# Two expert layers: sorting through memory replaced by a gather ahead of each slot and an accumulating write after it

### What is the reference?

```python
x = x + _L0_attn_a_ref(_layernorm(x), ...)      # RWKV
x = x + _L0_ffn_ref(_layernorm(x), ...)         # experts, a
x = x + _L0_attn_b_ref(_layernorm(x), ...)      # Mamba
x = x + _L0_ffn_ref(_layernorm(x), ...)         # experts, b

def _L0_ffn_ref(x, gate_w, w1, w2, w3):         # E = 8, TOP_K = 2, D = 512, M = 1792
    x_flat = x.reshape(-1, d)                   # 2048 tokens
    router_probs = jax.nn.softmax(x_flat @ gate_w, axis=-1)
    topk_w, topk_idx = jax.lax.top_k(router_probs, TOP_K)
    topk_w = topk_w / jnp.sum(topk_w, axis=-1, keepdims=True)
    idx_flat = topk_idx.reshape(-1)
    sort_idx = jnp.argsort(idx_flat)
    x_rep_sort = jnp.take(x_flat, sort_idx // TOP_K, axis=0)
    group_sizes = jnp.bincount(idx_flat, length=E).astype(jnp.int32)
    h = jax.lax.ragged_dot(x_rep_sort, w1, group_sizes)
    h = jax.nn.silu(h) * jax.lax.ragged_dot(x_rep_sort, w3, group_sizes)
    out_sort = jax.lax.ragged_dot(h, w2, group_sizes)
    out_rep = jnp.take(out_sort, jnp.argsort(sort_idx), axis=0).reshape(-1, TOP_K, d)
    return jnp.einsum('tkd,tk->td', out_rep, topk_w).reshape(b, s, d)
```

### What was edited?

The route no longer scatters rows. VectorE makes, for each choice, a one-hot of its place within its unit of 128 rows and a one-hot of its unit (39 units) times the token's number and the share; 32 products on TensorE give, for each place of the sorted order, the token that stands there and its share. The normalized tokens are stored in token order (`rows`).

In the expert phase GpSimd gathers the rows of slot s+1 at the start of slot s with an indirect DMA for each 128 rows, then (layer a) splits six of the 132 chunks, then waits for the result of slot s. The result is multiplied by the share when VectorE drains it (ScalarE drained it before), and added to x in memory by an indirect DMA with `compute_op=add`. The rows of the results (`ys`) are free for the next slot once these have landed. In layer b x is copied to the output after the last slot but one, and the last slot's rows are summed on the core and written over it. The combine is gone.

```diff
@@ moe_route, gpsimd
-            pool.wait_ge(s_pos, 1)
-            for k in range(2):
-                for n in range(TILES):
-                    pool.indirect_dma_start(
-                        out=sorted_x[:, :], out_offset=bass.IndirectOffsetOnAxis(ap=pos[:, k, n:n + 1], axis=0),
-                        in_=h[:, n, :], in_offset=None).then_inc(s_sc, 16)
-            pool.wait_ge(s_sc, 16 * 2 * TILES)
@@ moe_route, vector
+            step(dve.tensor_tensor(out=reached[:, :, :, :].rearrange("p k n u -> p (k n) u"),
+                                   in0=bounds[:, :].unsqueeze(1).to_broadcast([P, 2 * TILES, U + 1]),
+                                   in1=bc(posf[:, :, :].rearrange("p k n -> p (k n)"), [P, 2 * TILES, U + 1]),
+                                   op=ALU.is_le))
+            step(dve.tensor_reduce(unit[:, :, :].rearrange("p k n -> p (k n)"),
+                                   reached[:, :, :, 1:U + 1].rearrange("p k n u -> p (k n) u"), AX_X, ALU.add))
...
+            for k in range(2):
+                dve.tensor_tensor(out=at_lane[:, k, :, :], in0=lanes[:, :].unsqueeze(1).to_broadcast([P, TILES, P]),
+                                  in1=bc(place[:, k, :], [P, TILES, P]), op=ALU.is_equal).then_inc(s_lane, 1)
+                step(dve.tensor_tensor(out=reached[:, k, :, 0:U], in0=reached[:, k, :, 0:U],
+                                       in1=reached[:, k, :, 1:U + 1], op=ALU.subtract))
+                for m, value in enumerate((token[:, :], share[:, :, k])):
+                    dve.tensor_tensor(out=units_of[:, k, :, m, :], in0=reached[:, k, :, 0:U],
+                                      in1=bc(value, [P, TILES, U]), op=ALU.mult).then_inc(s_units, 1)
...
@@ moe_route, tensor
+            for k in range(2):
+                pe.wait_ge(s_lane, k + 1)
+                pe.wait_ge(s_units, 2 * k + 2)
+                for n in range(TILES):
+                    last = pe.matmul(B.bank(key)[:, 0:2 * U], at_lane[:, k, n, :],
+                                     units_of[:, k, n, :, :].rearrange("p m u -> p (m u)"),
+                                     start=k == 0 and n == 0, stop=k == 1 and n == TILES - 1)
@@ moe_experts, sync
+            sp.wait_ge(s_free, SLOTS)
+            if out is not None:
+                sp.dma_start(out.rearrange("(p n) c -> p (n c)", p=P), x[0:TOK, :].rearrange("(p n) c -> p (n c)", p=P)
+                             ).then_inc(s_out, 16)
@@ moe_experts, gpsimd
+            def gather(s, i, kind):
+                known(take, s, i, kind).then_inc(s_take, 1)
+                pool.wait_ge(s_take, s + 1)
...
+                for t in range(kind):
+                    pool.indirect_dma_start(
+                        out=xs[:, t, :], out_offset=None, in_=rows[:, :],
+                        in_offset=bass.IndirectOffsetOnAxis(ap=take[:, t:t + 1], axis=0)).then_inc(s_x[t], 16)
+            def add(s, i, kind):
+                give_to(s, i, kind)
+                for t in reversed(range(kind)):
+                    pool.wait_ge(s_y[t], s + 1)
+                    pool.sem_inc(s_go, 1)
+                    pool.indirect_dma_start(
+                        out=x[:, :], out_offset=bass.IndirectOffsetOnAxis(ap=give[:, t:t + 1], axis=0),
+                        in_=ys[:, t, :], in_offset=None, compute_op=ALU.add).then_inc(s_add[t], 16)
+                for t in range(kind):
+                    pool.wait_ge(s_add[t], 16 * s + 16)
+                pool.sem_inc(s_free, 1)
+            def slot(s, i, kind, later, first=False, last=False):
+                if later:
+                    pool.wait_ge(s_first, 2)
+                    pool.wait_ge(T.filled(("x", 1)), T.last(s, ("x", 1)))
+                    for t in range(kind):
+                        pool.wait_ge(s_x[t], 16 * s + 16)
+                    gather(s + 1, i + 1 if later == kind else 0, later)
+                    if split:
+                        for k in range(TIMES):
+                            split_later(s * TIMES + k, not (last and k == TIMES - 1), not (first and k == 0))
+                    add(s, i, kind)
...
-                split_later(0, True, False)
-                with pool.Fori(1, count // BUFS - 1) as t:
-                    split_later(t, True)
-                split_later(count // BUFS - 1, False)
@@ moe_experts, scalar
-                act.wait_ge(s_st, 16 * s + 16)
-                for t in reversed(range(kind)):
-                    key = ("y", t)
-                    act.wait_ge(Y.filled(key), Y.after(s, key))
-                    act.activation(ys[:, t, :], Y.bank(key)[:, :], ACT.Copy).then_inc(Y.drained(key), 1)
...
@@ moe_experts, vector, at the end of a slot
+                dve.wait_ge(s_free, s + 1)
+                for t in reversed(range(kind)):
+                    key = ("y", t)
+                    dve.wait_ge(Y.filled(key), Y.after(s, key))
+                    dve.tensor_tensor(out=ys[:, t, :], in0=Y.bank(key)[:, :],
+                                      in1=share[:, bass.ds(unit(s, i, kind, t), 1)].to_broadcast([P, D]), op=ALU.mult
+                                      ).then_inc(Y.drained(key), 1)
...
@@ moe_experts, tensor, before the next slot's rows are turned
-                        pe.wait_ge(s_x, 16 * s + 32)
+                        for t in range(later):
+                            pe.wait_ge(s_x[t], 16 * s + 32)
...
-def moe_combine(nc, x_in, x_out, sorted_y, pos, share, name):
```

More of the change, by code:

```diff
@@ L791 @@
 SORTED = FULL * SLOT + SINGLES * P
+UNITS_SORTED = SORTED // P
 UNITS = TOK // P
@@ L805, in moe_layout, with moe @@
     return {"gate": by_row(a["ffn_gate_w"]), "experts": experts}
-def moe(nc, con, x_in, x_out, w, sorted_x, sorted_y, tag, fill, split=None):
+def moe(nc, con, x, w, rows, tag, split=None, out=None):
     with ExitStack() as ctx:
@@ L815, in keep, with moe_route @@
             return ctx.enter_context(nc.sbuf_tensor(f"moe_{tag}_{name}", shape, dt))
-        pos = keep("pos", [P, 2, TILES], I32)
-        share = keep("share", [P, TILES, 2])
+        row = keep("row", [P, UNITS_SORTED], I32)
+        share = keep("share", [P, UNITS_SORTED])
         wrow = keep("wrow", [1, FULL + SINGLES], I32)
[L819 to L824, removed]
+        moe_route(nc, con, x, w, rows, row, share, wrow, "route_" + tag)
+        moe_experts(nc, con, w, rows, x, out, row, share, wrow, "experts_" + tag, split)
+def moe_route(nc, con, x_in, w, rows, row, row_share, wrow, name):
     ph = Phase(nc, name)
@@ L832, in moe_route @@
     jobs += [("logits", SEQS - 1)]
-    jobs += [("within", 0), ("tile", 0)]
+    jobs += [("within", 0), ("tile", 0), ("rows", 0)]
     B = Banks(ph, "psum", jobs, 8)
@@ L875, in moe_route @@
     ones8 = sb("ones8", [P, E])
+    U = UNITS_SORTED
+    share = sb("share", [P, TILES, 2])
+    bounds = sb("bounds", [P, U + 1])
+    lane = sb("lane", [P, U])
+    lanes = sb("lanes", [P, P])
+    token = sb("token", [P, TILES])
+    unit = sb("unit", [P, 2, TILES])
+    place = sb("place", [P, 2, TILES])
+    reached = sb("reached", [P, 2, TILES, U + 1])
+    units_of = sb("units_of", [P, 2, TILES, 2, U])
+    at_lane = sb("at_lane", [P, 2, TILES, P])
+    none = sb("none", [P, U])
+    rowf = sb("rowf", [P, U])
     s_x = [sem(f"x_loaded{g}") for g in range(SEQS)]
@@ L880, in moe_route @@
     s_z = sem("zeros_made")
-    s_fill = sem("sorted_rows_zeroed")
+    s_fill = sem("padding_rows_zeroed")
     s_stats = sem("stats_ready")
@@ L888, in moe_route @@
     s_ch = sem("choice_ready")
-    s_pos = sem("positions_ready")
-    s_sc = sem("rows_scattered")
+    s_units = sem("units_ready")
+    s_lane = sem("lanes_ready")
+    s_hst = sem("h_stored")
     ph.begin()
@@ L900, in _ @@
             sp.dma_start(gate[:, :, :], w["gate"]).then_inc(s_g, 16)
[L901 to L905, removed]
+            sp.wait_ge(s_z, 1)
+            for t in (rows, x_in):
+                sp.dma_start(t[TOK:TOK + P, :], zero[:, :]).then_inc(s_fill, 16)
+            for g in range(SEQS):
+                sp.wait_ge(s_h, NT * g + NT)
+                sp.dma_start(rows[g * SEQ:(g + 1) * SEQ, :].rearrange("(n p) c -> p n c", p=P),
+                             h[:, NT * g:NT * g + NT, :]).then_inc(s_hst, 16)
+            sp.wait_ge(s_fill, 32)
+            sp.wait_ge(s_hst, 16 * SEQS)
         @block.gpsimd
@@ L916, in _ @@
                       allow_small_or_imprecise_dtypes=True).then_inc(s_c, 1)
-            if fill:
-                pool.wait_ge(s_fill, 16 * (SORTED // P + 1))
-            pool.wait_ge(s_pos, 1)
-            for k in range(2):
-                for n in range(TILES):
-                    pool.indirect_dma_start(
-                        out=sorted_x[:, :], out_offset=bass.IndirectOffsetOnAxis(ap=pos[:, k, n:n + 1], axis=0),
-                        in_=h[:, n, :], in_offset=None).then_inc(s_sc, 16)
-            pool.wait_ge(s_sc, 16 * 2 * TILES)
+            pool.iota(bounds[:, :], [[P, U + 1]], base=0, channel_multiplier=0,
```

(145 more changed lines are left out.)

### What does the profiler show before the change?

How to read it: one execution, slowest core, us unless ns; L and a number is a source line. 1 busy time by engine, 2 the same in 40 slices (tenths; PEclk the granted TensorE clock), 3 DMA queues, 4 the chain that set the end, 5 groups by cost and what they waited for, 6 DMA issues and landing times. The chain is left out here.

```text
span 5565.5 us, 88481 instructions
## 1 busy us (share of the span) xinstructions
PE 4999.8 (90%) x29416; PEld 4222.6 (76%) x29416; DVE 3737.1 (67%) x4814; ACT 2854.6 (51%) x4703; POOL 1079.1 (19%) x955
## 2 busy tenths in 40 slices
PE   7888964999999994599999999999984999999995
PEld 3554454999999884478888888888864999999984
DVE  3665563888876686468777878777863655665686
ACT  1111212555555573366666666666642555555574
POOL 1221025888860002010101010101102000000002
PEclk9999986999999997699999999999985999999998
DMA  1000026888885587555554555454523455445487
GB/s 67 23 0 23 15 84 239 335 350 354 327 331 211 199 316 272 186 170 170 185 185 169 170 195 172 166 202 163 176 92 153 189 197 229 180 183 228 193 330 277
DMA packets 336315, 1072.50 MB, mean 193 GB/s; under 512 B 35856, under 2 KB 53648, under 8 KB 334576
## 3 DMA queue, kind: packets, MB, share of 16 engines
q1 hardware_dynamic: 285712, 913.73, 44.3%
q0 software_dynamic: 39808, 137.39, 6.3%
q10 hardware_dynamic: 10720, 20.45, 0.9%
HBM read 928.83 MB, written 142.61 MB: 193 GB/s over the span
## 5 line engine op out<-in xcount | busy, mean ns | idle before, releaser
L1351 DVE TENSOR_TENSOR experts_a_wlo<-experts_a_raw,experts_a_whi 128x1024 fp32r<-128x1024 f32 x483 | 714.4, 1486 | 188.3 <-ACT experts_a_whi L1296 177.7
L1351 DVE TENSOR_TENSOR experts_b_wlo<-experts_b_raw,experts_b_whi 128x1024 fp32r<-128x1024 f32 x483 | 588.5, 1225 | 251.7 <-ACT experts_b_whi L1296 239.6
L1296 ACT ACTIVATE experts_a_whi<-experts_a_raw 128x1024 fp32r<-128x1024 f32 x483 | 508.0, 1056 | 205.0 <-PE experts_a_down_bank L1413 110.1
L1296 ACT ACTIVATE experts_b_whi<-experts_b_raw 128x1024 fp32r<-128x1024 f32 x483 | 508.0, 1056 | 202.0 <-PE experts_b_down_bank L1413 109.9
L1411 PE MATMUL experts_a_up_bank<-experts_a_xhi,experts_a_whi 128*128 128x256 f32 x1792 | 509.0, 284 | 8.6 <-DVE experts_a_wlo L1351 8.4
L1411 PE MATMUL experts_b_up_bank<-experts_b_xhi,experts_b_whi 128*128 128x256 f32 x1792 | 508.0, 283 | 3.0 <-DVE experts_b_wlo L1351 3.0
L1412 PE MATMUL experts_b_up_bank<-experts_b_xlo,experts_b_whi 128*128 128x256 f32 x1792 | 507.9, 283 | 0.0
L1413 PE MATMUL experts_b_up_bank<-experts_b_xhi,experts_b_wlo 128*128 128x256 f32 x1792 | 507.8, 283 | 0.0
L1412 PE MATMUL experts_a_up_bank<-experts_a_xlo,experts_a_whi 128*128 128x256 f32 x1792 | 507.7, 283 | 0.0
L1413 PE MATMUL experts_a_up_bank<-experts_a_xhi,experts_a_wlo 128*128 128x256 f32 x1792 | 507.7, 283 | 0.0
L2185 DVE SCALAR_TENSOR_TENSOR groups_xc<-groups_proj_bank,groups_cvec,groups_xc 128x511 f32<-128x511 f32 (+2 forms) x576 | 427.9, 747 | 38.2 <-ACT groups_xc L2070 16.5
(11 more groups left out here) (427 smaller groups left out, 12629.7 us busy)
## 6 DMA issues: line engine op xcount, KB each, us to landing
experts_a_raw<-in_experts SPq DMA_DIRECT2D x483, 512.0 KB, 14.8
experts_b_raw<-in_experts SPq DMA_DIRECT2D x483, 512.0 KB, 12.8
groups_wp<-wsplit SPq DMA_DIRECT2D x320, 512.0 KB, 3.7
wsplit<-experts_a_wtwo POOLq DMA_DIRECT2D x132, 512.0 KB, 6.8
groups_L<-cum_rows SPq DMA_DIRECT2D x128, 512.0 KB, 3.7
groups_wo<-wsplit SPq DMA_DIRECT2D x128, 512.0 KB, 5.5
experts_a_wraw<-in_wall POOLq DMA_DIRECT2D x132, 256.0 KB, 7.5
sorted_x<-route_a_zero SPq DMA_DIRECT2D x40, 256.0 KB, 5.2
```

Source lines behind the costliest of these rows:

```text
L1296: act.activation(whi[r][:, :], raw[c][:, :], ACT.Copy).then_inc(s_hi[r], 1)
L1351: return dve.tensor_tensor(out=out, in0=whole, in1=hi.bitcast(F32), op=ALU.subtract)
```

### What were the times without the change?

| what | value |
|---|---|
| median of 3 runs | 5553.48 us (5549.44 to 5576.91) |
| profiled execution | 5567.04 us, its span 5565.5 us |
| mean granted clock of TensorE | 0.945 |
| busy: TensorE / VectorE / ScalarE / GpSimd | 90% / 67% / 51% / 19% |
| VectorE, 128x1024 subtraction of the weight split (L1351), 483 in each layer | 1486 ns in a, 1225 ns in b |
| DMA, moved over the span | 1072.50 MB, 193 GB/s |

### What did the forecast say?

In the expert phases TensorE was taken to bound the kernel, with unoverlapped work around them. 5553 less 85 (combine) less 44 (scatter) plus 25 (GpSimd in layer a's small slots) gave 5449 us, range 5410 to 5495.

### Faster or slower?

The kernel now needs 1.4% less time.

The changed kernel took 5478.68 us (median of four runs, 5472.90 to 5485.77) against 5554.15 us (5549.44 to 5576.91): a ratio of 0.9864, 95% interval 0.9844 to 0.9885. That is a gain of 75 us: the time lies inside the forecast range, and the gain is 29 us short of the forecast 104.

What follows compares the result with a forecast made beforehand.

Steps and rivals of the forecast that it cites:

- The combine goes: End of both expert layers: gathers of 54 us (b) and 50 us (a) give way to about 10 us each; gain about 85.
- The copy of the output: Layer b, last slot: the copy of the output should hide in that slot.
- The scatter goes: Before each layer's experts: 48 us until rows can be loaded gives way to cheaper work; gain about 2 x 22 us.
- GpSimd's share of a small slot costs 25 us: Layer a's small slots: GpSimd's turn of about 41 us outlasts their 34 us, so rows come late; 25 us charged.
- VectorE's extra 39 drains stay hidden: Expert phases: the 39 drains added to VectorE cost no time.
- The feared landing of 30 us: Layer a: accumulating writes landing in 30 us, not 5, cost some 245 us, kernel near 5670; slower by over 0.5%: 0.07.

### Why was the prediction right, and where 30 us of it went?

The forecast was 5449 us (5410 to 5495); the kernel took 5478.68. The gain of 75 us is the removal of two serial pieces from each expert layer, less what layer a's small slots give back. (A slot is one pass through an expert's weights: 16 large ones of 256 rows in each layer, then 7 small ones of 128.)

- *The combine goes, about 85 us* (the gathers that bring each token's two results back, less the last slot's own write). Right: the stretch from layer a's last result to Mamba's first work fell from 64.7 to 23.9 us, that from layer b's last result to the end from 57.2 to 12.3 us, together 86 us. The copy of the output landed in 15.6 us within the last slot, as forecast.
- *The scatter goes, 2 x 22 us* (the indirect writes that sorted the rows in memory, less what replaces them). Right in sum: 27.0 us in layer a, 19.2 us in layer b.
- *GpSimd's share of a small slot costs 25 us.* This is the term that failed. Layer a's seven small slots grew by 54.7 us together, its large ones by 4.6. With 54.7 in place of 25 the forecast's sum gives 5479 us. The prediction priced only GpSimd's turn (gather, six splits of weight chunks, accumulating write and its landing): at 41 us a turn, against 34 us a slot, rows come late. The turn was 45.6 us, partly because an accumulating write took about 9 us to land in these slots, not 5. But the rows were never late in the changed kernel: they landed some 11 us before TensorE turned them (8.5 in the last slot). The cause is another: **the pacing moved 36 of GpSimd's 132 chunk splits from large slots, where VectorE has room, into small ones, where it hasn't, and there they slow VectorE's weight subtractions from 1224 to 1646 ns.** With all splitting put back into the large slots the small ones took 245.6 us in place of 305.5, and the kernel 5435.3 us. With 36 chunks moved into the small slots of the kernel before, which has no gather and no accumulating write, these took 311.4 us in place of 250.8: the whole loss by itself.
- The turn is a second limit close behind. Waited loads in the place of the splitting, at turns of about 40 us, made TensorE wait for rows and cost 22.4 us. But relief of the turn gained nothing: with the wait for the landing moved out of it the kernel took 5498.2 us. That the charge of 25 us is close to these 22.4 is luck: in the changed kernel late rows cost nothing, and the 54.7 us came from another engine.
- Why small slots and not large: in the small slots VectorE was busy 211 of 251 us before, with GpSimd idle; in the large ones 742 of 973 us, with GpSimd splitting through most of them.
- *"VectorE's extra 39 drains stay hidden"* was right: layer b's small slots, with the drains on VectorE, took 245.8 us, 4.7 less than before.
- The page of before held the warning: the same 128x1024 subtraction took 1486 ns in layer a and 1225 ns in layer b. The prediction used that row as a price for other work and didn't ask where the difference would be felt.
- The feared landing of 30 us for an accumulating write did not come: 7.3 us at the median of layer a.
- Left open: why the small slots grew to 51 us, not 45.6, when the wait for the landing was moved out of GpSimd's turn. A subtraction took 1853 ns in the mean of one such slot, against 1690 in the changed kernel. In that run the six chunks fell on the up-projections, in step with pairs of subtractions; in the changed kernel part of them fell on the down-projections. No run separated this.

### What carries over to other kernels?

When a change paces background work of one engine by the stages of another, look up which engine shares something with it, and how busy that one is in every kind of stage: a mean of 67% hid a stage at 84%. A serial gather or scatter between two phases is worth its length, less what must still stand in its place (here 57.2 us became 12.3, and 64.7 became 23.9), and both can be forecast from the timeline. Before a wait is put down to a transfer, look up when that transfer landed: the rows suspected here had lain there for 11 us. When two limits lie close together, relieving the one that doesn't hold shows nothing; take each away alone, or put each alone into the kernel before.

### What did the runs show of the hardware?

VectorE and GpSimd slowed each other, and of VectorE's operations in the small slots only the one with both inputs in SBUF, the working memory on the chip. The 128x1024 subtraction of two SBUF tiles took 1.2 us alone and 2.3 us beside a chunk split; the second of GpSimd's two operations on a chunk took 2.16 us at the median and 1.27 at the least. The 128x256 operations of VectorE that read one input from PSUM, the memory of TensorE's results, kept their 415 ns, with splitting and without. The Trainium skill, "SBUF — State Buffer", section "Who interferes with whom", says that a VectorE instruction with two SBUF inputs contends with a GpSimd instruction that reads SBUF, and that one with at most one SBUF input, outside the engine's two-port modes, doesn't; these numbers agree with both halves.

An accumulating write of 128 rows of 2 KB landed in 7.3 us at the median in layer a, beside 5.9 us for a gather of as many rows there, and 2.2 us for the plain indirect write at the end, when nothing else moved.

In layer a's small slots after the change TensorE waited 3.2 to 3.7 us once in each of six slots, just before it turned the next rows. Right behind each of these waits its granted clock was at the lower of its two levels (1.2 GHz), as in this stretch behind the wait shown above (columns as before; the clock is the number after the five busy times):

```profile
2039.00:2042.40 3.40, 3.40 (x11) 2.72 (x11) 1.79 (x2) 1.33 (x2) 2.81 (x3) 0.50 0.98 343
```

Over the stage the mean was 0.96, and 0.95 with the waited loads. Where the waits at this place were at most 1.4 us, before the change and with the splitting in large slots alone, it was 1.00.
